# Expert results added straight into the output tensor, without the copy of rows at the end

**Trace summary.** How to read it: one execution, slowest core, us unless ns; L and a number is a source line. 1 busy time by engine, 2 the same in 40 slices (tenths; PEclk the granted TensorE clock), 3 DMA queues, 4 the chain that set the end, 5 groups by cost and what they waited for, 6 DMA issues and landing times. The chain is left out here.

```text
span 1418.8 us, 19470 instructions
## 1 busy us (share of the span) xinstructions
PE 1230.9 (87%) x7230; PEld 860.3 (61%) x7230; DVE 759.5 (54%) x1928; ACT 514.3 (36%) x1135; POOL 254.1 (18%) x256
## 2 busy tenths in 40 slices
PE   5888789998989898989889988976389999999990
PEld 3555445555556464646635544544279999999990
DVE  2787654747565656566524455554246455554620
ACT  1123234343343433343324434422245445363520
POOL 2200010101010111111110022223203233232331
PEclk9899679999999999999989999996599999999996
DMA  3154000003000300000061001101333444435224
GB/s 79 35 153 133 1 1 1 1 1 108 1 1 1 109 1 1 1 1 1 1 259 42 12 35 34 45 34 57 88 91 69 107 79 98 106 72 138 26 25 106
DMA packets 57725, 76.41 MB, mean 54 GB/s; under 512 B 11360, under 2 KB 51552, under 8 KB 57056
## 3 DMA queue, kind: packets, MB, share of 16 engines
q1 hardware_dynamic: 44080, 57.94, 13.8%
q0 software_dynamic: 11904, 15.31, 6.4%
q10 hardware_dynamic: 1648, 1.90, 0.5%
HBM read 49.62 MB, written 28.66 MB: 55 GB/s over the span
## 5 line engine op out<-in xcount | busy, mean ns | idle before, releaser
L1975 POOL DMA_INDIRECT mixed_rows<-shared,token_of x64 | 105.8, 1653 | 290.0 <-DMA mixed_rows<-shared,token_of 194.6
L1101 DVE TENSOR_REDUCE neg_max<-banks 128x8 f32<-128x1024 f32 x64 | 78.2, 1222 | 129.2 <-PE banks L724 126.5
L2015 PE MATMUL banks<-w_proj_hi,gelu_hi 128*120 128x256 f32 x512 | 144.2, 282 | 1.4 <-DVE shared L2069 1.4
L2015 PE MATMUL banks<-w_proj_hi,gelu_lo 128*120 128x256 f32 x512 | 143.2, 280 | 0.0
L2015 PE MATMUL banks<-w_proj_lo,gelu_hi 128*120 128x256 f32 x512 | 142.8, 279 | 0.0
L2050 ACT ACTIVATE hidden<-banks 128x480 f32<-128x480 f32 x128 | 71.5, 559 | 167.2 <-issue 159.1
L2103 DVE TENSOR_TENSOR gelu_lo<-hidden,gelu_hi 128x480 fp32r<-128x480 f32 x128 | 84.4, 659 | 88.4 <-ACT gelu_hi L2052 88.4
L996 ACT ACTIVATE probsT<-banks 128x512 f32<-128x512 f32 x128 | 69.5, 595 | 159.2 <-PE banks L750 159.2
L822 PE MATMUL banks<-h1T,w 128*128 128x512 f32 x224 | 103.9, 606 | 3.9 <-ACT h1T L1000 3.4
L833 PE MATMUL banks<-w,ff1T 128*128 128x256 f32 x448 | 106.2, 385 | 0.0
L2000 PE MATMUL banks<-x_expertT_hi,w_fc_hi 128*128 128x480 f32 x256 | 98.6, 385 | 5.4 <-issue 5.4
(11 more groups left out here) (264 smaller groups left out, 2299.0 us busy)
## 6 DMA issues: line engine op xcount, KB each, us to landing
w<-in_L_txt_W SPq DMA_DIRECT2D x8, 1024.0 KB, 8.3
w_raw<-in_L_ffn_c_fc SPq DMA_DIRECT2D x8, 1024.0 KB, 6.7
w_raw<-in_L_ffn_c_proj SPq DMA_DIRECT2D x8, 1024.0 KB, 8.1
dispatched<-zero_rows SPq DMA_DIRECT2D x4, 1950.0 KB, 18.0
shared<-dispatched SPq DMA_DIRECT2D x16, 487.5 KB, 4.8
mixed_rows<-hidden SPq DMA_DIRECT2D x24, 128.0 KB, 1.8
tok_x<-in_x SPq DMA_DIRECT2D x8, 256.0 KB, 3.5
out<-mixed_rows SPq DMA_DIRECT2D x2, 768.0 KB, 7.5
```

The lines of the kernel that those rows point to most:

```text
L1101: ch.link(nc.vector.tensor_reduce(out=NM[:], in_=ps[:, BA:BA + 2, :].rearrange("p b (i l) -> p (b i) l", i=4), op=ALU.max, axis=AX.X, nega ...
L1975: pool.indirect_dma_start(out=s["acc"], out_offset=bass.IndirectOffsetOnAxis(ap=TI[:, n % RING, t:t + 1], axis=0), in_=YO[:, n % 2, t, :], ...
L2015: last = nc.tensor.matmul(ps[0:CT, 5 + t % 2, 0:D], GH[x][:, h, m, t * CT:(t + 1) * CT], PJ[e % 2][y][:, m, :], start=((m, x, y) == (0, 0, ...
```

**Starting point.**

- median of 3 runs: 1421.44 us
- the profiled execution, its own time: 1420.84 us
- its span in the profile: 1418.8 us
- TensorE busy: 1230.9 us, 87%
- GpSimd busy: 254.1 us, 18%
- mean granted TensorE clock: 0.936
- read from and written to device memory: 49.62 MB, 28.66 MB

**Computes.**

```python
N_EXP = 8; TOP_K = 2; CAP_FACTOR = 1.25          # capacity 960 rows for each expert
def _moe_forward(x, w_g, c_fc, c_proj):
    ...
    exp_batches = jnp.einsum('nec,nd->ecd', sec_mask, xf)            # rows to their slots
    h = jax.nn.gelu(jnp.einsum('ecd,edh->ech', exp_batches, c_fc), approximate=False)
    exp_out = jnp.einsum('ech,ehd->ecd', h, c_proj)
    out = jnp.einsum('nec,ecd->nd', cb, exp_out)                     # weighted, back to their tokens
    return out.reshape(B, T, D)
...
h = h + _L0_ffn_ref(_layernorm(h, axis=-1), L0_ffn_w_g, L0_ffn_c_fc, L0_ffn_c_proj)
return h
```

**Change tried.** The scatter-adds and the fill go to the output tensor, which is now declared with 3200 rows, the 128 for empty slots last. The final four copies, and the waits of ScalarE and SyncE that belong to them, are left out; SyncE still waits until all adds have landed. The host takes the first 3072 rows.

```diff
-        s["acc"] = nc.dram_tensor("mixed_rows", [N + P, D], F32, kind="Internal").ap()
+        s["acc"] = out
...
             weights_raw(E - 1, 1)
-            out = s["out"].rearrange("b t d -> (b t) d")
             for h in range(2):
                 sp.wait_ge(g[f"sw_added{h}"], 16 * E * TH)
-            for i in range(2):
-                sp.dma_start(out[i * (N // 4):(i + 1) * (N // 4), :], s["acc"][i * (N // 4):(i + 1) * (N // 4), :]).then_inc(g["out_stored"], 16)
-            sp.wait_ge(g["out_stored"], START + 16 * 4)
...
-            out = s["out"].rearrange("b t d -> (b t) d")
-            for h in range(2):
-                act.wait_ge(g[f"sw_added{h}"], 16 * E * TH)
-            for i in range(2, 4):
-                act.dma_start(out[i * (N // 4):(i + 1) * (N // 4), :], s["acc"][i * (N // 4):(i + 1) * (N // 4), :]).then_inc(g["out_stored"], 16)
...
-    out = nc.dram_tensor("out", (B, TPB * P, D), F32, kind="ExternalOutput").ap()
+    out = nc.dram_tensor("out", (N + P, D), F32, kind="ExternalOutput").ap()
     program(nc, a, out)
     r = _run(nc, [arrays], core_ids=[0])
-    return r.results[0]["out"]
+    return r.results[0]["out"][:N].reshape(B, TPB * P, D)
```

More of the change, by code:

```diff
@@ L1897, in expert_phase @@
         names = ["ew_loaded0", "ew_loaded1", "xe_loaded0", "xe_loaded1", "xe_tr", "xt_hi", "xt_done", "fc_mm", "w_split0", "w_split1",
-                 "fc_hi", "fc_lo", "pj_hi", "pj_lo", "gelu_done", "g_hi", "g_split", "down_mm", "meta_eq", "meta_done", "ye_done", "sw_added0", "sw_added1", "out_stored"]
+                 "fc_hi", "fc_lo", "pj_hi", "pj_lo", "gelu_done", "g_hi", "g_split", "down_mm", "meta_eq", "meta_done", "ye_done", "sw_added0", "sw_added1"]
         return {n: sem(n) for n in names}
```

**Forecast.** The prediction took transfers alone to bound the end: the last add lands at 1406.6 us, then 1.1 us of closing work gives a span of 1407.7, 11.1 less, so a median of 1410.3 us, between 1408.6 and 1412.0 eight times in ten.

**Effect.** Run time went down by 0.67%.

| | before | after |
|---|---|---|
| median | 1421.44 us (7 runs, 1420.16 to 1425.64) | 1412.79 us (7 runs, 1409.67 to 1416.43) |
| ratio of the times | | 0.9933, 95% interval 0.992 to 0.9946 |
| profiled execution, its time and span | 1420.84 us, 1418.8 us | 1413.9 us, 1412.1 us |
| span ends after the last add was issued | 16.1 us | 6.9 us |
| mean granted TensorE clock | 0.936 | 0.934 |

A forecast was written before the change was run, and what follows sets the result against it.

The forecast's parts named there:

- the forecast 11.1 us: At the kernel's end, the span saved by removing the output copies, taking the median from 1421.4 to about 1410.3 us.
- Nothing else runs beside the copies, so they lie wholly on the path that sets the end.: After the last add lands at 1406.58 us, four output copies run alone, the last landing 5.6 to 11.1 us after issue.
- The last copy lands at 1417.7, as 11.1 us from 1406.6, and 1.1 us of closing work follow.: End of the kernel before: the last copy, taken as the slow one, lands at 1417.7 us; span ends at 1418.8.
- The same closing work follows behind the last add, 1.1 us of it.: End after the change: SyncE sees the last add land at about 1406.6 us, closing work follows, span about 1407.7.
- An add may be slower in another tensor.: Rival, scatter-adds into output: 7.0 us each, not 4.66, would end near 1500 us; little weight, slower by over 0.2%: 0.02.
- All ahead of the last adds stays in its place.: Before the tail: fill and 64 scatter-adds stay, only the address differs; last add still lands at about 1406.6 us.
- the forecast span of 1407.7: Whole kernel after the change: last add landed at about 1406.6 us plus the same closing work, 11.1 us less.

**Why the direction was right and the gain came out smaller than predicted.**

The main cause is what was forecast. In the kernel before no work beside the four output copies lasted as long as they did, and 12.2 us passed from their issue at 1406.58 to the end of the span at 1418.8. With the copies alone left out, and the adds still going to the internal tensor, the kernel took 1412.62 us against 1421.44 before (ratio 0.9937, 0.9915 to 0.9958), and the whole change took 1412.79 (ratio 0.9933, 0.992 to 0.9946): the copies are the gain, as far as the intervals tell. It came out smaller because GpSimd's DRAIN in the closing barrier, hidden behind the copies before, set the end after the change and took 2.4 us of it back.

The prediction was 1410.3 us within 1408.6 to 1412.0; the measured median of 1412.79 us lies 0.8 above the range. By the ratio the gain is 9.5 us with an interval of 7.7 to 11.4 us, in which the forecast 11.1 us still lies, so the times alone do not show the miss; the intervals inside the traces do. Point by point:

- **Nothing else runs beside the copies, so they lie wholly on the path that sets the end.** They did lie on it: the time from the last add's issue to the end of the span went from 16.1 to 6.9 us, 9.2 less. But something did run beside them, GpSimd's DRAIN, from 1402.5 to 1409.2 us.
- **The last copy lands at 1417.7, as 11.1 us from 1406.6, and 1.1 us of closing work follow.** This misplaced the landing. The 11.1 us are those of one of ScalarE's two copies, and SyncE's wait ended at 1418.4. The copies of ScalarE in the kernel before, by tile out (ns, and us to landing):

```profile
L2059 ACTq DMA_DIRECT2D out<-mixed_rows x2: 602/728/854, 1406.6 to 1407.2; - x2
...
DMA to landing us min/median/max: 9.3/10.2/11.1
```

  Counted from the second issue, 1407.2 + 11.1 = 1418.3. The work behind the copies was 0.4 us (1418.8 less 1418.4), so the gain could have been larger than 11.1 us. This error points the other way from the next one and hides part of it; that is luck.
- **The same closing work follows behind the last add, 1.1 us of it.** This is the step that failed. The term measured 3.0 us: after the change the last add landed at 1409.1, SyncE was free at 1409.2, and the span ended at 1412.1. GpSimd's DRAIN in the closing barrier, which had ended at 1409.2 behind the copies and out of sight, ended at 1411.9, 2.7 us after SyncE was done, and the barrier waited for it. With the DRAIN left out of the changed kernel the span ended 4.5 us after the last add's issue in place of 6.9. With the DRAIN left out of the kernel before, the time stayed the same (ratio 1.0005, 0.9994 to 1.0017). So the real sum is 11.6 us (16.1 less 4.5) for the copies, less the 2.4 of the DRAIN: 9.2 us.
- **An add may be slower in another tensor.** It was not: first to last add 347.1 us before, 347.2 after, 346.8 with the internal tensor and no copies. The 347 us were shared out wrongly, over 16 steps: they hold 15 steps and the three adds behind the last step's first, so a step passes in (1388.71 less 1055.6) / 15 = 22.2 us and not 21.7. The forecast did not hang on it.
- **All ahead of the last adds stays in its place.** In the changed kernel's profile it came 2.5 us later, which, with 1.9 us more closing work than forecast, makes the whole distance from the forecast span of 1407.7 to 1412.1. It is not the change: the shift is there before the first instruction that differs, and kernels with and without the change show it or not. The load of the last text layer's weights and the zero fill of the 128 spare rows, before (ns, then first and last start):

```profile
L193 SPq DMA_DIRECT2D w<-in_L_txt_W x4: 469/470/784, 90.4 to 472.8; - x4
```

```profile
L1385 SPq DMA_DIRECT2D mixed_rows<-zero_rows x1: 526/526/526, 726.0 to 726.0; - x1
```

  After:

```profile
L193 SPq DMA_DIRECT2D w<-in_L_txt_W x4: 464/469/471, 89.7 to 471.8; - x4
```

```profile
L1385 SPq DMA_DIRECT2D out<-zero_rows x1: 642/642/642, 728.6 to 728.6; - x1
```

  The changed kernel without the DRAIN, then the kernel before without it, copies and all:

```profile
L1385 SPq DMA_DIRECT2D out<-zero_rows x1: 718/718/718, 726.0 to 726.0; - x1
```

```profile
L1385 SPq DMA_DIRECT2D mixed_rows<-zero_rows x1: 502/502/502, 728.5 to 728.5; - x1
```

  At 472 us the changed kernel is 1.0 us ahead, at 726 us it is 2.6 behind. In between, the granted TensorE clock (third number from the end of a row) differs; before:

```profile
450.00:500.00 50.00, 45.92 (x318) 26.23 (x320) 33.13 (x81) 19.22 (x43) 6.48 (x10) 1.00 0.26 77
600.00:650.00 50.00, 46.22 (x295) 24.87 (x294) 27.29 (x64) 21.04 (x46) 4.57 (x7) 1.00 0.00 1
```

  After:

```profile
450.00:500.00 50.00, 46.21 (x292) 26.72 (x287) 32.59 (x80) 18.65 (x42) 6.49 (x10) 0.93 0.25 77
600.00:650.00 50.00, 46.52 (x283) 24.35 (x281) 24.93 (x59) 19.95 (x43) 4.58 (x7) 0.93 0.00 1
```

  0.93 of full speed over 50 us is some 7 us at the lower of the two levels (1.2 in place of 2.4 GHz). From 500 to 550 us it is the other way round, 0.97 before and 1.00 after. All seven traces fit this. The unchanged kernel without the DRAIN has the two stretches at 0.93 and takes 256.9 us from the weights' last load (471.6) to the zero fill, as the changed kernel does (256.8). The other five have 1.00 there and take 253.2 to 254.0 us. So the dips go with the shift, and neither goes with the change; what brings the dips on stays open. This varies from run to run of one kernel: 13 runs of the kernel before on one chip had spans from 1411.9 us (clock 0.939) to 1423.8 us (0.929). The median of the changed kernel's seven runs still lies 2.5 us above the forecast; the longer closing work accounts for 1.9 us of that, the rest is within this scatter.

The Trainium skill says in "Perfetto Trace Analysis", section "DMA Instruction — SWDGE (GPSIMD)", that the profiler ends such an instruction when its descriptors are written, not when the data has moved. The trace agrees: the last add's record is over at 1405.19 + 1.57 = 1406.8 us, and SyncE, which waits for its data, goes on at 1409.2. What comes after the last record of an engine is not empty time.

**What to carry to other kernels.**

When a tail that hides everything else is taken away, list what every engine still has to do up to the closing barrier, and take the latest of those ends, not the old gap behind the old last transfer. Here one look at the barrier's own instructions before the change (GpSimd's DRAIN until 1409.2, 2.6 us behind the last add's landing) would have put the new end near 1409.2 + 0.2 = 1409.4, a gain of 9.4 us in place of 11.1. Here the DRAIN could then be left out as well, as SyncE waits for all adds itself: the changed kernel without it took 1408.47 us, ratio 0.9902 to the kernel before. Where single executions scatter by ten microseconds, compare intervals inside the trace, from a common event to the end; they repeated to 0.3 us among the kernels with the same tail (6.9, 6.6 and 6.7 us).

**What the runs showed of the hardware.**

- A barrier DRAIN on GpSimd behind scatter-adds took 6.6 to 6.9 us when it began beside the last issue, and 2.99 us when it began after the last add had landed. In the changed kernel's barrier SyncE's took 0.007 us, VectorE's 0.52, ScalarE's 0.64 and TensorE's 2.31. What GpSimd does in those 3 us stays open.
- Scatter-adds of 120 rows ran at the same pace, 4.6 to 4.7 us each when one waits for the other, into an internal tensor and into the output tensor.
- With GpSimd's DRAIN left out, the span ended 0.5 us after SyncE saw the last add land.
